# GAT row selection: one-hots compared directly in transposed form, in pairs, and 18 of 64 columns instead of 15 on TensorE

## The chip, the cores and the metric

One Trainium2 chip, one core. The metric is device time in microseconds (us) of one execution; lower is better. The kernel before has a median of 15645.96 us over 3 runs (15641.89 to 15653.43).

## What is computed

Two graph layers on 12500 nodes (32 features) and 412500 edges sorted by destination. The first is an edge network with a segment maximum. The second is three graph attention (GAT) layers one behind the other, and each is, cut to what matters:

```python
h = (x @ W.T).reshape(n, heads, ch)
a_s = (h * att_s[None]).sum(-1)
a_d = (h * att_d[None]).sum(-1)
logits = leaky_relu(a_s[src] + a_d[dst], neg_slope)
m = segment_max(logits, dst)
ex = exp(logits - m[dst])
denom = segment_sum(ex, dst)
alpha = ex / (denom[dst] + 1e-16)
out = segment_sum(alpha[:, :, None] * h[src], dst) + bias
```

The change concerns `h[src]` and `a_s[src]`: for each of 412500 edges, a row of a table of 12500 nodes has to be fetched.

## The kernel before

**Tiling.** Each of the 128 partitions holds COLS = 3223 consecutive edges, so a column is 128 edges, one for each partition. A GAT layer walks the columns in NB = 50 blocks of CB = 64 columns, plus a tail of 23. Two buffers, `slotg[k]` with k = 0 and 1, take the blocks in turn. A table row is ROW = 36 floats: two halves of HW = 18, each a constant 1.0, 16 features and an attention logit; without the two constants it is FG = 34 floats.

**Two ways to fetch a column.** Of the 64 columns of a block, PG = 49 are fetched by GpSimd (POOL): one indirect DMA for each column, issued by `gather_one` (L642), whose 128 row numbers lie in `index` in SBUF. The other KG = 15 are fetched by TensorE. The table (98 rows for each partition, 12544 in all) lies in SBUF as `parts`, split into a high and a low half so that the sum of the two is exact. The 98 rows form C2 = 7 groups of C1 = 14. For one column:

1. VectorE compares: `onehot_e` (128 edges x 896 bf16) is 1 where `iota_key` equals the edge's key, a `tensor_scalar` with one number for each partition (L1369, function `ohe`). The edge is on the partition.
2. TensorE turns it: 7 transposes of 128x128 (L856), so that the table's partition is on the partition, the edge in the free dimension.
3. ScalarE copies the result from PSUM into `onehot_t`, fp32r (L988, function `copies`).
4. TensorE multiplies: 7 groups x 2 halves = 14 matmuls with 476 = C1 x FG columns each, summed into one PSUM bank (L870). Each edge then has its group of 14 rows.
5. VectorE picks one of the 14: a multiplication with `onehot_c1` (L1394) and a sum over the 14 (L1401), which in `picked` lie 34 floats apart, into `slotg[k]`.

`before_reuse` gives the waits for the rings: RE = 4 compared one-hots, RT = 2 turned, RS = 4 results in PSUM.

**A block on VectorE** (functions `window`, `blockg`, `columns`): `blockg` of block b waits until the 49 gathers of b have landed (L1435 is the first that needs them), makes logits, running maxima and the inputs of exp (L1435 to L1445), multiplies the 64 rows with their weights (L1453, 128x2176), and runs 34 scans along the columns (L1458). Into this the columns of block b+1 are woven: column 0 ahead of the wait, column 1 ahead of L1453, one more after each 5 scans (SPACE = 5), the rest behind. Then `s_sum` lets SyncE (SP) store the block (L557), and POOL may gather block b+2 into the buffer. The gathers of b+1 lie between, so there is about a block's time of room.

**Queues.** Each engine has its order written out by hand, in loops over pairs of blocks. SP in `one_round`: wait for the gathers of b, load the indices of b+2, wait for the sums and store, load the flags and the destination logits. ScalarE: 3 copies, the exp of a block, the other copies. TensorE: `fetch_block`, with the transposes of column i+1 ahead of the matmuls of column i.

**Around the layers.** In the stage before GAT, POOL gathers one column after another from `x` (L642, `nd_all<-in_x`), while VectorE at its start counts the edges of each node with one-hots (L1142: `tensor_tensor` of two SBUF operands, bf16, one of which repeats one value along its innermost dimension). Between two layers POOL fetches the ends of the nodes' sums (`nd_all<-scan_d`) and scatters `ad_d` (L646), and VectorE finishes the nodes (L1304 to L1323), takes the new table and builds `parts` (L1355 to L1357).

Of the kernel before, what the change touches and what calls it, by code (L numbers as in the profile page):

```python
# [12 lines left out]
F32 = mybir.dt.float32  # L13
# [8 lines left out]
P = 128  # L22
# [4 lines left out]
def gnn_program(nc, x, src, dst, edge, w1, b1, w2, b2, gat, ea1, out):  # L27
# [25 lines left out]
    KG = 15  # L53
# [4 lines left out]
    RE, RT, RS = 4, 2, 4  # L58
    assert NCOL == C1 * C2 and C1 * FG <= 512 and C2 * P <= 1024 and KG >= RS

    def before_reuse(i, n0, ring):


        if i < ring:
            if isinstance(n0, int) and n0 == 0:
                return None
            last = i + ring * ((KG - 1 - i) // ring)
            return n0 - (KG - 1 - last)
        return n0 + (i - ring + 1)
# [27 lines left out]
    flags_d = nc.dram_tensor("flags_d", (2, EP), F32, kind="Internal").ap()  # L97
    src_dv = src_d.rearrange("(p j) -> p j", p=P)
# [8 lines left out]
    with ctx:  # L107
# [14 lines left out]
        onehot_e = [dst_f[:, i * C2 * P // 2:(i + 1) * C2 * P // 2].bitcast(BF16) for i in range(RE - 1)]  # L122
        onehot_e.append(sb("onehot_e3", [P, C2 * P], BF16)[:, :])
        oht = over("onehot_t", dst_at + (RE - 1) * C2 * P * 2, [P, RT, C2 * P], F32R)
        onehot_t = [oht[:, i, :] for i in range(RT)]
        assert (RE - 1) * C2 * P * 2 + RT * C2 * P * 4 <= COLS * 4
        keys = sb("keys", [P, NB, KG], F16)
        c1s = sb("c1s", [P, NB, KG], F16)
        key_b = sb("key_b", [P, 2, KG])
        iota_key = sb("iota_key", [P, C2 * P], F16)  # L130
        iota_c1 = sb("iota_c1", [P, C1], F16)
        ident_b = sb("ident_b", [P, P], BF16)
# [8 lines left out]
        flagb = over("flagb", digit_at + 4 * CB * 4, [P, 2, 2, CB], F32)  # L141

# [36 lines left out]
        picked = xt_sb[:, :, :].rearrange("p a n -> p (a n)")[:, 0:2 * C1 * FG].rearrange("p (a n) -> p a n", a=2)  # L179
# [87 lines left out]
        sel_ps = [psum[:, (2 + i) * 512:(2 + i) * 512 + C1 * FG] for i in range(RS)]  # L267
        oht_ps = [psum[:, (6 + i) * 512:(7 + i) * 512].bitcast(BF16)[:, 0:C2 * P] for i in range(2)]
# [76 lines left out]
        s_ohe = sem("s_ohe")  # L345
        s_oht = sem("s_oht")
# [38 lines left out]

        block = ctx.enter_context(nc.Block())
# [9 lines left out]
        def _(sp):  # L396
# [88 lines left out]
            sp.dma_start(flags_dv[:, 1, :], reset[:, :]).then_inc(s_flagd, 16)  # L485
            sp.wait_ge(s_xscat, 16 * NCOL)
# [30 lines left out]
            sp.wait_ge(s_flagd, 32)  # L517

            for l in range(3):

# [11 lines left out]
                for k in range(2):  # L532
                    if l == 0:
                        sp.wait_ge(s_xs[k], 16 * CB * ROUNDS + (16 * TAIL if k == 0 else 0))
                    else:
                        sp.wait_ge(s_g[l - 1][k], 16 * PG * ROUNDS + (16 * TAIL if k == 0 else 0))
                    load_index(k, k * CB, CB)
                    load_flags(k, k * CB, CB)

# [29 lines left out]
                with sp.Fori(0, ROUNDS - 1) as r:  # L569
                    for k in range(2):  # L570
                        one_round(k, r * (2 * CB) + k * CB, (r + 1) * (16 * PG), r * 2 + (done + k + 1), CB)
# [10 lines left out]
        def _(pool):  # L582
# [15 lines left out]
            step(pool.iota(iota_ki, pattern=[[1, C2 * P]], base=0, channel_multiplier=0))  # L598
# [131 lines left out]
        def _(pe):  # L730
# [36 lines left out]

            def block0(k, use, base, blocks, n, attrs=None):
# [78 lines left out]
            def fetch_block(n0):  # L847


                def transposes(i):  # L850
                    pe.wait_ge(s_ohe, n0 + (i + 1))
                    past = before_reuse(i, n0, RT)
                    if past is not None:
                        pe.wait_ge(s_ohc, past)
                    for c in range(C2):
# [4 lines left out]
                transposes(0)  # L860
                for i in range(KG):
                    if i + 1 < KG:
                        transposes(i + 1)
# [13 lines left out]
            for l in range(3):  # L877
                for q in range(len(QUARTERS)):
                    table(l, q)
                first = l * NB * KG  # L880
                fetch_block(first)
                fetch_block(first + KG)
                with pe.Fori(1, ROUNDS) as r:
                    for k in range(2):
                        fetch_block(r * (2 * KG) + (first + k * KG))
# [3 lines left out]
        def _(act):  # L889
# [76 lines left out]
            for l in range(3):  # L966
# [14 lines left out]
                def copies(n0, columns):  # L981

                    for i in columns:
                        act.wait_ge(s_oht, n0 + (i + 1))
# [3 lines left out]
                        act.activation(onehot_t[i % RT], oht_ps[i % RT], ACT.Copy).then_inc(s_ohc, 1)  # L988

                first = l * NB * KG  # L990
                copies(first, range(KG))
                for b in range(2):
                    copies(first + (b + 1) * KG, range(3))
                    exps(done + b + 1, CB)
                    copies(first + (b + 1) * KG, range(3, KG))
                with act.Fori(1, ROUNDS - 1) as r:
                    for k in range(2):
                        copies(r * (2 * KG) + (first + (k + 1) * KG), range(3))
                        exps(r * 2 + (done + k + 1), CB)
                        copies(r * (2 * KG) + (first + (k + 1) * KG), range(3, KG))  # L1000
                copies(first + (NB - 1) * KG, range(3))
                exps(done + NB - 1, CB)
                copies(first + (NB - 1) * KG, range(3, KG))
# [10 lines left out]
        def _(dve):  # L1014
# [178 lines left out]
            flat = [dst_f[:, i * NB * KG:(i + 1) * NB * KG] for i in range(3)]  # L1193
# [4 lines left out]
            link(stt(keys[:, :, :].rearrange("p b j -> p (b j)"), flat[0], float(P), flat[1], ALU.mult, ALU.add))  # L1198
            mark(dve.tensor_copy(iota_key[:, :], iota_ki))
            mark(dve.tensor_copy(iota_c1[:, :], iota_i[:, 0:C1]))  # L1200
            mark(dve.tensor_copy(ident_b[:, :], ident[:, :]))
# [136 lines left out]
            for l in range(3):  # L1338
# [13 lines left out]
                heads = [t.rearrange("p (c k) -> p c k", k=HW - 1) for t in (parts[:, 0, :], parts[:, 1, :])]  # L1352
                features = tab[:, 0:NCOL, :].rearrange("p c (h k) -> p (c h) k", h=2)[:, :, 1:HW]
                cut = nd_all[:, 0:NCOL * FG].rearrange("p (c k) -> p c k", k=HW - 1)
# [193 lines left out]
```

## Time and profile before

| | |
|---|---|
| median of 3 runs | 15645.96 us |
| the profiled execution's own time | 15672.05 us |
| its span in the profile | 15670.4 us |
| POOL busy | 12014.3 us, 77% |
| PE (TensorE matmul) busy | 10743.9 us, 69% |
| DVE (VectorE) busy | 8533.7 us, 54% |
| ACT (ScalarE) busy | 2984.7 us, 19% |
| gathers of the GAT blocks (L642, `ringg<-table_d`) | 7419 |
| columns by TensorE | 3 x 50 x 15 = 2250 |

POOL's indirect DMAs are software-issued: busy is the time in which POOL works on one, and between two there is a time called "issue", in which it waits for nothing that the profile shows. PE's busy time comes from modelled ends of pipelined matmuls, so distances from start to start say more than durations. In the rows, the number behind x is a count, `out<-in` names the tensors, and a bracket at the end is idle time ahead of an instruction and what ended it. `PEclk` is the granted TensorE clock as a share of full speed (2.4 GHz).

### The profile page before, as it was taken

How to read it: one execution, taken by the hardware profiler on the slowest of the kernel's cores; microseconds unless marked ns; L12 is line 12 of the kernel's file. 1: busy time of each engine (PE TensorE's matmuls, PEld its weight loads, DVE VectorE, ACT ScalarE, POOL GpSimd, SP SyncE). 2: the span in 40 equal slices, each digit the busy share in tenths (PEclk: the TensorE clock that was granted, in tenths of full speed). 3: DMA queues.
4: the chain of work that ended last, by engine and by line, in shares of the span. 5: the costliest groups of instructions: out<-in, count | busy, mean ns of one | idle time of the engine just before them, and what ended most of it. 6: DMA issues, size and time to landing. Idle time of an engine off the chain costs nothing.

```text
span 15670.4 us, 183486 instructions
## 1 busy us (share of the span) xinstructions
PE 10743.9 (69%) x60398; PEld 8480.2 (54%) x60398; DVE 8533.7 (54%) x19151; ACT 2984.7 (19%) x4125; POOL 12014.3 (77%) x11562
## 2 busy tenths in 40 slices
PE   2310499954443588888885588888884688888883
PEld 2210255532322477777774477777773567777773
DVE  8950133321211466666665466666664466666664
ACT  0000133321221122222221122222221122222221
POOL 8887777777776777777777777777777777777777
PEclk9999755555555799999997799999997799999996
DMA  4011345533332111111111111111111111111111
GB/s 168 12 39 26 72 101 106 111 74 78 67 79 53 22 35 35 38 35 35 35 35 33 24 35 35 35 35 35 35 38 29 24 35 35 35 37 36 35 35 31
DMA packets 608677, 741.07 MB, mean 47 GB/s; under 512 B 279987, under 2 KB 515331, under 8 KB 569285
## 3 DMA queue, kind: packets, MB, share of 16 engines
q1 hardware_dynamic: 194595, 431.49, 10.6%
q0 software_dynamic: 373296, 252.19, 10.0%
q10 hardware_dynamic: 40688, 56.23, 1.0%
q8 instruction: 44, 0.72, 0.0%
q14 instruction: 54, 0.44, 0.0%
HBM read 384.85 MB, written 354.20 MB: 47 GB/s over the span
## 4 chain that ended last, share of the span: by engine, by line
POOL 75%; issue 23%; DMA 1%; PE 0%; DVE 0%; POOLq 0%; SPq 0%; ACT 0%; DVEq 0%
POOL ringg L642 47%; POOL nd_all L642 25%; POOL ad_d L646 2%; DMA nd_all<-in_x,index 1%; POOL xd_d L646 1%; POOL xs_d L663 0%; PE psum L801 0%; PE psum L791 0%; DMA prev_i<-in_dst 0%; DVE ringg L1458 0%; PE psum L780 0%; POOL index L639 0%; DVE ringg L1231 0%; DMA scan_d<-ringg 0%; DMA ring<-xs_d 0%
## 5 line engine op out<-in xcount | busy, mean ns | idle before, releaser
L642 POOL DMA_INDIRECT ringg<-table_d,index x7419 | 7403.1, 998 | 2262.4 <-issue 2262.4
L870 PE MATMUL psum<-parts,onehot_t 128*128 128x476 f32 x31500 | 7611.1, 395 | 1506.0 <-ACT onehot_t L988 1506.0
L870 PEld LDWEIGHTS psum<-parts,onehot_t 128*128 128x128 f32 x31500 | 5992.5, 196 | 2364.9 <-ACT onehot_t L988 866.7
L642 POOL DMA_INDIRECT nd_all<-in_x,index x3223 | 3763.0, 1168 | 976.1 <-issue 964.4
L988 ACT ACTIVATE onehot_t<-psum 128x896 fp32r<-128x896 bf16 x2250 | 2033.8, 917 | 5530.6 <-PE psum L856 5502.4
L1401 DVE TENSOR_REDUCE ringg<-xt_sb 128x34 f32<-128x476 f32 x2250 | 2357.8, 1048 | 0.4
L1394 DVE TENSOR_TENSOR xt_sb<-psum,h_sb 128x476 f32<-128x476 f32 x2250 | 1445.5, 642 | 1467.2 <-PE psum L870 1438.0
L780 PE MATMUL psum<-ident,ring 128*96 128x128 f32 x3224 | 786.2, 397 | 1717.5 <-DMA ring<-xs_d 1717.5
L780 PEld LDWEIGHTS psum<-ident,ring 128*96 128x96 f32 x3224 | 603.5, 210 | 1773.3 <-DMA ring<-xs_d 865.0
L1458 DVE TENSOR_TENSOR_SCAN ringg<-ex,sumc,ringg 128x64 f32<-128x64 f32 (+1 forms) x5202 | 1372.2, 331 | 5.4
L1215 DVE COPY same_b<-same 128x64 f32 (+2 forms) x51 | 10.6, 207 | 2256.7 <-DMA ringg<-xd_d 2256.7
L925 ACT ACTIVATE xt_sb<-psum 96x512 f32<-96x512 f32 x806 | 478.0, 593 | 3620.1 <-PE psum L780 3619.1
L856 PE MATMUL psum<-ident_b,dst_f 128*128 128x128 bf16 x12600 | 995.1, 221 | 180.2 <-DVE dst_f L1369 180.2
L856 PEld LDWEIGHTS psum<-ident_b,dst_f 128*128 128x128 bf16 x12600 | 712.1, 98 | 591.4 <-issue 380.1
L801 PEld LDWEIGHTS psum<-w_sb,h_sb 128*128 128x128 f32 x3224 | 687.2, 300 | 627.3 <-issue 626.2
L1435 DVE TENSOR_TENSOR lg<-ringg,adb 128x128 f32<-128x128 f32 x153 | 57.4, 375 | 1733.2 <-DMA ringg<-table_d,index 1666.9
L801 PE MATMUL psum<-w_sb,h_sb 128*128 128x64 f32 x3224 | 822.5, 408 | 109.9 <-DVE maxc L1235 109.9
L1369 DVE TENSOR_SCALAR dst_f<-iota_key,key_b 128x896 bf16<-128x896 f16 x1800 | 883.5, 491 | 0.1
L1231 DVE TENSOR_TENSOR_SCAN ringg<-reset_b,maxc,psum 128x64 f32<-128x64 f32 (+1 forms) x1632 | 391.4, 321 | 899.6 <-PE psum L801 899.6
L791 PE MATMUL psum<-xt_sb,w_sb 96*64 96x256 f32 x3224 | 833.0, 613 | 0.2 <-ACT xt_sb L925 0.2
L1142 DVE TENSOR_TENSOR ringg<-iota_b,digits 128x2048 bf16<-128x2048 bf16 (+1 forms) x404 | 804.6, 2033 | 6.9
L753 PE MATMUL psum<-ringg 128*128 128x98 bf16 x3223 | 299.9, 282 | 651.1 <-DVE ringg L1142 651.1
(210 smaller groups left out, 4261.2 us busy)
## 6 DMA issues: line engine op xcount, KB each, us to landing
scan_d<-ringg SPq DMA_DIRECT2D x150, 1152.0 KB, 4.8
ringg<-table_d,index POOLq DMA_INDIRECT x7419
xd_d<-ringg ACTq DMA_DIRECT2D x1, 51568.0 KB, 150.4
nd_all<-in_x,index POOLq DMA_INDIRECT x3223
xs_d<-nd_all POOLq DMA_DIRECT2D x50, 1024.0 KB, 4.2
ringg<-xd_d SPq DMA_DIRECT2D x50, 1024.0 KB, 10.9
ring<-xs_d SPq DMA_DIRECT2D x50, 1024.0 KB, 12.1
scan_d<-ringg SPq DMA_DIRECT2D x50, 1024.0 KB, 4.6
```

The lines of the kernel that those rows point to most:

```text
L642: pool.indirect_dma_start(out=rows, out_offset=None, in_=table, in_offset=bass.IndirectOffsetOnAxis(ap=index, axis=0)).then_inc(signal, 16)
L780: last = pe.transpose(t_ps[i % 2][0:3 * D, q * P:(q + 1) * P], slot0[k][:, GW * i + j, :], ident[:, :])
L791: last = pe.matmul(h_ps[g % 2][h * HID:(h + 1) * HID, 0:2 * P], w1_sb[:, :], xt_sb[0:3 * D, g % 2, 2 * h * P:2 * (h + 1) * P], start=True, ...
L801: last = pe.matmul(v_ps[:, j:j + 2, :], h_sb[:, g % 2, q * P:(q + 1) * P], w2_sb[:, :], start=True, stop=True)
L856: last = pe.transpose(oht_ps[i % RT][:, c * P:(c + 1) * P], onehot_e[i % RE][:, c * P:(c + 1) * P], ident_b[:, :])
L870: last = pe.matmul(sel_ps[i % RS], onehot_t[i % RT][:, c * P:(c + 1) * P], parts[:, part, c * C1 * FG:(c + 1) * C1 * FG], start=c + part = ...
L988: act.activation(onehot_t[i % RT], oht_ps[i % RT], ACT.Copy).then_inc(s_ohc, 1)
L1142: last = tt(rows[:, 0:n, :], iota_b[:, 0:values].unsqueeze(1).broadcast_to([P, n, values]), digits[:, d, 0:n].unsqueeze(2).broadcast_to([P ...
L1369: ts(onehot_e[i % RE], iota_key[:, :], key_b[:, m, i:i + 1], None, ALU.is_equal).then_inc(s_ohe, 1)
L1394: tt(mine, prod, onehot_c1[:, k, i, :].unsqueeze(2).broadcast_to([P, C1, FG]), ALU.mult).then_inc(s_pick, 1)
L1401: dve.reduce_sum(slotg[k][:, PG + i, :].rearrange("p (h k) -> p h k", h=2)[:, :, 1:HW], picked[:, i % 2, :].rearrange("p (c h k) -> p h k ...
L1458: last = dve.tensor_tensor_scan(rows[:, :, c], ex[:, 0, h, 0:n], rows[:, :, c], sumc[:, c:c + 1], ALU.mult, ALU.add)
```

## The change

The one-hot is no longer made with the edge on the partition and then turned; it is compared in turned form at once. For that each column's 128 keys must lie in the free dimension, the same on all partitions. So the keys of all 900 columns (50 x 18) are turned once by TensorE (8 transposes), stored to DRAM (`keys_d`) and, block by block, loaded broadcast to all partitions (18 x 128 f16, 4608 bytes for each partition; `keyb`, SP's queue). `iota_key` now numbers table rows down the partitions. The compare is a `tensor_tensor` of two SBUF operands, f16 in and bf16 out, over two columns (2 x 896 elements). ScalarE widens a pair from SBUF to fp32r; TensorE's transposes are gone; a pair takes 28 matmuls into two banks; pick and sum work on pairs (2 x 476). `parts` is ordered (group, half, feature, row of 14), so the 14 candidates lie side by side. TensorE fetches 18 columns of a block (9 pairs), POOL 46. The ring sizes, in pairs, are 3, 2, 3.

```diff
-    KG = 15
+    KG = 18
+    KP = KG // 2
     PG = CB - KG
...
-    RE, RT, RS = 4, 2, 4
+    RE, RT, RS = 3, 2, 3
...
+            sp.wait_ge(s_keyt, KT)
+            whole = NB * KG // P
+            sp.dma_start(keys_d[0:whole * P, :].rearrange("(m q) p -> q m p", q=P),
+                         keys_t[:, 0:whole, :]).then_inc(s_keyd, 16)
+            sp.dma_start(keys_d[whole * P:NB * KG, :], keys_t[0:NB * KG - whole * P, whole, :]).then_inc(s_keyd, 16)
             sp.wait_ge(s_xscat, 16 * NCOL)
...
+                def load_keys(b, k):
+                    part = keys_d.rearrange("(b i) p -> b (i p)", i=KG)[bass.ds(b, 1), :]
+                    sp.dma_start(keyb[:, k, :, :].rearrange("q i p -> q (i p)"),
+                                 part.broadcast_to([P, KG * P])).then_inc(s_keyb[l][k], 16)
...
-                def one_round(k, j0, gathered, blocks, n1):
+                def one_round(k, j0, gathered, blocks, n1, keys=None, compared=None):
+                    if keys is not None:
+                        sp.wait_ge(s_ohb, compared)
+                        sp.sem_inc(s_past, 1)
+                        load_keys(keys, k)
                     sp.wait_ge(s_g[l][k], gathered)
...
-            step(pool.iota(iota_ki, pattern=[[1, C2 * P]], base=0, channel_multiplier=0))
+            step(pool.iota(iota_ki, pattern=[[P, C2], [0, P]], base=0, channel_multiplier=1))
...
-            def fetch_block(n0):
-                def transposes(i):
...
-                        last = pe.transpose(oht_ps[i % RT][:, c * P:(c + 1) * P],
-                                            onehot_e[i % RE][:, c * P:(c + 1) * P], ident_b[:, :])
-                    last.then_inc(s_oht, 1)
...
+            def fetch_block(n0, k0):
+                for i in range(KP):
                     pe.wait_ge(s_ohc, n0 + (i + 1))
                     past = before_reuse(i, n0, RS)
                     if past is not None:
                         pe.wait_ge(s_pick, past)
+                    for t in range(2):
+                        for c in range(C2):
+                            for part in range(2):
+                                last = pe.matmul(sel_ps[i % RS][:, t, :], onehot_t[:, (k0 + i) % RT, t, c, :],
+                                                 parts[:, part, c * C1 * FG:(c + 1) * C1 * FG],
+                                                 start=c + part == 0, stop=c + part == C2)
                     last.then_inc(s_sel, 1)
...
-                        act.wait_ge(s_oht, n0 + (i + 1))
+                        act.wait_ge(s_ohb, n0 + (i + 1))
...
-                        act.activation(onehot_t[i % RT], oht_ps[i % RT], ACT.Copy).then_inc(s_ohc, 1)
+                        act.activation(onehot_t[:, (k0 + i) % RT, :, :, :], onehot_b[:, i % RE, :, :, :],
+                                       ACT.Copy).then_inc(s_ohc, 1)
...
-                link(ts(cut.bitcast(I32), features.bitcast(I32), -(1 << 12), None, ALU.bitwise_and))
-                link(dve.tensor_copy(heads[0], cut))
-                link(tt(heads[1], features, heads[0].bitcast(F32), ALU.subtract))
+                for h in range(2):
+                    mark(ts(cut[:, :, h, :, :].bitcast(I32), features[:, :, h, :, :].bitcast(I32), -(1 << 12), None,
+                            ALU.bitwise_and))
+                dve.wait_ge(s_v, count[0])
+                link(dve.tensor_copy(parts[:, 0, :], nd_all[:, 0:NCOL * FG]))
+                for h in range(2):
+                    mark(tt(heads[1][:, :, h, :, :], features[:, :, h, :, :], heads[0][:, :, h, :, :].bitcast(F32),
+                            ALU.subtract))
...
-                    ts(onehot_e[i % RE], iota_key[:, :], key_b[:, m, i:i + 1], None,
-                       ALU.is_equal).then_inc(s_ohe, 1)
+                    tt(onehot_b[:, i % RE, :, :, :],
+                       iota_key[:, :, :].unsqueeze(1).broadcast_to([P, 2, C2, P]),
+                       keyb[:, k, 2 * i:2 * i + 2, :].unsqueeze(2).broadcast_to([P, 2, C2, P]),
+                       ALU.is_equal).then_inc(s_ohb, 1)
...
-                        tt(mine, prod, onehot_c1[:, k, i, :].unsqueeze(2).broadcast_to([P, C1, FG]),
+                        tt(picked, prod, onehot_c1[:, k, 2 * i:2 * i + 2, :].unsqueeze(2).broadcast_to([P, 2, FG, C1]),
                            ALU.mult).then_inc(s_pick, 1)
...
-                        dve.reduce_sum(slotg[k][:, PG + i, :].rearrange("p (h k) -> p h k", h=2)[:, :, 1:HW],
-                                       picked[:, i % 2, :].rearrange("p (c h k) -> p h k c", c=C1, h=2),
+                        rows = slotg[k][:, PG + 2 * i:PG + 2 * i + 2, :].rearrange("p a (h k) -> p (a h) k", h=2)
+                        dve.reduce_sum(rows[:, :, 1:HW], picked.rearrange("p a (h k) c -> p (a h) k c", h=2),
                                        X).then_inc(s_row, 1)
```

The weaving of `blockg` is otherwise kept: one pair takes the place that one column had, so pairs 0 to 7 lie ahead of `s_sum` and pair 8 behind. `picked` has one buffer instead of two. The key copy (L1379) and the identity in bf16 go.

## Rows read from the trace of the kernel before

**Rows 1.** The page: busy time and the chain, by engine.

```profile
PE 10743.9 (69%) x60398; PEld 8480.2 (54%) x60398; DVE 8533.7 (54%) x19151; ACT 2984.7 (19%) x4125; POOL 12014.3 (77%) x11562
...
POOL 75%; issue 23%; DMA 1%; PE 0%; DVE 0%; POOLq 0%; SPq 0%; ACT 0%; DVEq 0%
```

**Rows 2.** The page's groups: busy, mean ns, idle before, releaser.

```profile
L642 POOL DMA_INDIRECT ringg<-table_d,index x7419 | 7403.1, 998 | 2262.4 <-issue 2262.4
...
L1435 DVE TENSOR_TENSOR lg<-ringg,adb 128x128 f32<-128x128 f32 x153 | 57.4, 375 | 1733.2 <-DMA ringg<-table_d,index 1666.9
...
L1142 DVE TENSOR_TENSOR ringg<-iota_b,digits 128x2048 bf16<-128x2048 bf16 (+1 forms) x404 | 804.6, 2033 | 6.9
```

**Rows 3.** Lines L642 and L1369 by themselves: duration in ns, min/median/max.

```profile
L642 POOL DMA_INDIRECT ringg<-table_d,index x7419: 941/947/6757, 5286.1 to 15509.3; - x196
...
L1369 DVE TENSOR_SCALAR dst_f<-iota_key,key_b x1800: 431/446/680, 5176.5 to 15447.1; 128x896 bf16<-128x896 f16 x180
```

**Rows 4.** Timeline of one block's weighting: start, duration in us.

```profile
8981.12 2.41 DVE L1453 TENSOR_TENSOR ringg<-ringg,ex 128x2176 f32<-128x2176 f32 x1
8981.57 2.79 POOL L642 DMA_INDIRECT ringg<-table_d,index  x1 [0.31 <-issue]
```

**Rows 5.** Timeline behind a layer's end: VectorE and POOL.

```profile
8564.39 1.09 DVE L1307 TENSOR_TENSOR ring<-nd_all,rden 128x896 f32<-128x896 f32 x1
8564.70 1.60 POOL L642 DMA_INDIRECT nd_all<-scan_d,end_i  x1 [0.30 <-issue]
...
8567.36 1.09 DVE L1313 SCALAR_TENSOR_TENSOR ring<-ring 128x896 f32<-128x896 f32 x1
8567.86 1.41 POOL L642 DMA_INDIRECT nd_all<-scan_d,end_i  x1 [0.30 <-issue]
```

**Rows 6.** L642 in two stretches: length, busy (count), clock, DMA.

```profile
60.00:1040.00 980.00, 842.34 (x436) 1.00 0.20 62
1100.00:1700.00 600.00, 384.22 (x406) 1.00 0.10 24
```

**Rows 7.** VectorE by form: busy, mean ns, idle before.

```profile
L1175 DVE TENSOR_TENSOR same<-dst_f 128x3222 f32<-128x3222 f32 x1 | 3.5, 3516 | 0.0
...
L1069 DVE TENSOR_SCALAR digit_f<-digit_f 128x3223 f32<-128x3223 f32 x1 | 1.8, 1839 | 0.0
...
L1279 DVE TENSOR_REDUCE nt<-ring 128x28 f32<-128x896 f32 x6 | 6.5, 1086 | 0.2
```

**Rows 8.** Timeline of one column on VectorE, woven into the scans.

```profile
8988.05 0.66 DVE L1394 TENSOR_TENSOR xt_sb<-psum,h_sb 128x476 f32<-128x476 f32 x1
...
8988.60 0.47 DVE L1369 TENSOR_SCALAR onehot_e<-iota_key,key_b 128x896 bf16<-128x896 f16 x1
8988.96 1.07 DVE L1401 TENSOR_REDUCE ringg<-xt_sb 128x34 f32<-128x476 f32 x1
...
8989.93 1.34 DVE L1458 TENSOR_TENSOR_SCAN ringg<-ex,sumc,ringg 128x64 f32<-128x64 f32 x5
...
8991.16 0.65 DVE L1394 TENSOR_TENSOR xt_sb<-psum,h_sb 128x476 f32<-128x476 f32 x1
```

**Rows 9.** Ten blocks: PE, PEld, DVE, ACT, POOL busy, clock, DMA.

```profile
9000.00:9640.00 640.00, 547.02 (x3160) 454.93 (x3160) 440.52 (x957) 139.43 (x161) 490.18 (x492) 0.93 0.17 35
```

**Rows 10.** Timeline of TensorE over one column: transposes, then 14 matmuls.

```profile
9002.61 0.39 PEld L856 LDWEIGHTS psum<-ident_b,dst_f 128*128 128x128 bf16 x7 [0.25 <-issue]
...
9002.96 2.88 PEld L870 LDWEIGHTS psum<-parts,onehot_t 128*128 128x128 f32 x14
...
9003.22 0.92 ACT L988 ACTIVATE onehot_t<-psum 128x896 fp32r<-128x896 bf16 x1 [2.56 <-PE psum L856]
...
9006.09 0.39 PEld L856 LDWEIGHTS psum<-ident_b,onehot_e 128*128 128x128 bf16 x7 [0.25 <-issue]
```

**Rows 11.** Timeline: a scatter while `parts` is built.

```profile
5168.09 3.87 POOL L646 DMA_INDIRECT ad_d<-adt,start_i  x1 [0.30 <-issue]
```

**Rows 12.** As Rows 9, around a layer's first blocks.

```profile
5300.00:5420.00 120.00, 58.12 (x325) 48.43 (x326) 51.14 (x110) 15.91 (x19) 91.88 (x93) 0.73 0.14 26
```

More of the change, by code:

```diff
@@ L57, in gnn_program @@
     FG = 2 * (HW - 1)
-    RE, RT, RS = 4, 2, 4
-    assert NCOL == C1 * C2 and C1 * FG <= 512 and C2 * P <= 1024 and KG >= RS
+    RE, RT, RS = 3, 2, 3
+    assert NCOL == C1 * C2 and C1 * FG <= 512 and C2 * P <= 1024 and KG == 2 * KP
+    assert NB * KP % 6 == 0 and 2 * KP % 6 == 0
     def before_reuse(i, n0, ring):
[L64 to L68, printed above, removed]
+        if isinstance(n0, int) and n0 + i < ring:
+            return None
         return n0 + (i - ring + 1)
@@ L121, in gnn_program @@
         dst_f = sb("dst_f", [P, COLS])
[L122 to L127, printed above, removed]
+        onehot_b = over("onehot_b", dst_at, [P, RE, 2, C2, P], BF16)
+        assert RE * 2 * C2 * P * 2 <= COLS * 4
+        KT = -(-NB * KG // P)
+        keys_t = sb("keys_t", [P, KT, P], F16)
         c1s = sb("c1s", [P, NB, KG], F16)
-        key_b = sb("key_b", [P, 2, KG])
-        iota_key = sb("iota_key", [P, C2 * P], F16)
+        iota_key = sb("iota_key", [P, C2, P], F16)
         iota_c1 = sb("iota_c1", [P, C1], F16)
-        ident_b = sb("ident_b", [P, P], BF16)
         index = sb("index", [P, 2, CB], I32)
@@ L266, in gnn_program @@
         before_ps = psum[:, 5 * 512:5 * 512 + 1]
[L267 to L268 removed]
+        sel_ps = [psum[:, (2 + 2 * i) * 512:(4 + 2 * i) * 512].rearrange("p (a n) -> p a n", a=2)[:, :, 0:C1 * FG]
+                  for i in range(RS)]
         flag_ps = psum[0:1, 5 * 512 + 8:5 * 512 + 9]
@@ L344, in gnn_program @@
         s_keys = sem("s_keys")
-        s_ohe = sem("s_ohe")
-        s_oht = sem("s_oht")
+        s_keyf = sem("s_keyf")
+        s_keyp = sem("s_keyp")
+        s_keyt = sem("s_keyt")
+        s_keyd = sem("s_keyd")
+        s_keyb = [[sem(f"s_keyb{l}_{k}") for k in range(2)] for l in range(3)]
+        s_ohb = sem("s_ohb")
         s_ohc = sem("s_ohc")
@@ L384, in gnn_program @@
         s_out = sem("s_out")
+        flat = [dst_f[:, i * NB * KG:(i + 1) * NB * KG] for i in range(3)]
         block = ctx.enter_context(nc.Block())
@@ L766, in _ @@
             pe.matmul(before_ps, upper[:, :], tot[:, :], start=True, stop=True).then_inc(s_bef, 1)
+            pe.wait_ge(s_keyf, 1)
+            for m in range(KT):
+                n = min(P, NB * KG - m * P)
+                pe.transpose(t_ps[m // 4][0:n, m % 4 * P:(m % 4 + 1) * P], flat[2][:, m * P:m * P + n],
+                             ident[:, :]).then_inc(s_keyp, 1)
+            pe.wait_ge(s_keyt, KT)
             def block0(k, use, base, blocks, n, attrs=None):
@@ L979, in exps, with widen @@
                     act.activation(ex[:, :, :, 0:n], ex_in[:, :, :, 0:n], ACT.Exp).then_inc(s_ex, 1)
-                def copies(n0, columns):
-                    for i in columns:
-                        act.wait_ge(s_oht, n0 + (i + 1))
+                def widen(n0, k0, pairs):
+                    for i in pairs:
+                        act.wait_ge(s_ohb, n0 + (i + 1))
                         past = before_reuse(i, n0, RT)
@@ L1197, in _ @@
             digit(flat[0], c1s[:, :, :].rearrange("p b j -> p (b j)"), flat[2], link, C1)
-            link(stt(keys[:, :, :].rearrange("p b j -> p (b j)"), flat[0], float(P), flat[1], ALU.mult, ALU.add))
-            mark(dve.tensor_copy(iota_key[:, :], iota_ki))
+            stt(flat[2], flat[0], float(P), flat[1], ALU.mult, ALU.add).then_inc(s_keyf, 1)
+            mark(dve.tensor_copy(iota_key[:, :, :].rearrange("p c e -> p (c e)"), iota_ki))
             mark(dve.tensor_copy(iota_c1[:, :], iota_i[:, 0:C1]))
-            mark(dve.tensor_copy(ident_b[:, :], ident[:, :]))
+            dve.wait_ge(s_keyp, KT)
+            for m in range(KT):
+                n = min(P, NB * KG - m * P)
+                dve.tensor_copy(keys_t[0:n, m, :], t_ps[m // 4][0:n, m % 4 * P:(m % 4 + 1) * P]).then_inc(s_keyt, 1)
             dve.wait_ge(s_wc, 1)
@@ L1474, in window @@
                     blockg(k, CB, (r + 1) * (16 * PG), r * 2 + (done + k), n1,
-                           lambda wanted: columns(n1, 1 - k, wanted, ahead), use1=(r + (k + 1)) * 16)
-                    columns(n1, 1 - k, range(1 + -(-2 * (HW - 1) // SPACE), KG), ahead)
-                keys_of(0, 0)
-                keys_of(1, 1)
+                           lambda wanted: columns(n1, 1 - k, wanted, use1), use1=(r + (k + 1)) * 16)
+                    columns(n1, 1 - k, range(1 + -(-2 * (HW - 1) // SPACE), KP), use1)
+                c1_of(0, 0)
+                c1_of(1, 1)
                 for i in range(RE):
-                    ohe(first, 0, i)
+                    compare(first, 0, i, 16)
                 dve.memset(slotg[0][:, PG:CB, 0:ROW:HW], 1.0)
-                columns(first, 0, range(KG))
+                columns(first, 0, range(KP), 16)
                 spread_ad(0, CB, 16, done, first=True)
```

99 lines of the change are left out of this document (50 added, 49 removed).

## The prediction

> **What bounds the kernel now.** First the page: POOL is the busiest engine (77%), and the chain that ended last is POOL's 75% and "issue" 23% [rows 1]. Then the costliest groups: the 7419 gathers of the GAT blocks take 7403.1 us of POOL, and ahead of each lie 0.305 us of issue; VectorE on its side waits 1667 us in all for gathers at L1435 [rows 2]. So a block costs POOL 49 x (0.998 + 0.305) = 63.8 us, 150 of them 9577 us, and neither TensorE nor VectorE sets the pace. Third, what a gather costs when nothing is in its way: the median is 947 ns, not the mean's 998 [rows 3], so 1.252 us from start to start. The 7419 gathers therefore contain 7403.1 - 7419 x 0.947 = 377 us in which something holds them.
>
> What holds them is in the timelines. L1453, a multiplication of two SBUF operands, ends at 8983.53; the gather that started inside it takes 2.79 us, and ends 0.83 us behind it [rows 4]. The same with an operation of 1.09 us: L1307 ends 0.78 us into a gather, which takes 1.60 instead of 0.95, and L1313 ends 0.59 us in, which costs 0.46 us [rows 5]. In all three the hold is the end of VectorE's operation, counted from the gather's start, less 0.13 us. It looks as if the gather reads its indices 0.13 us in and can't while a two-input operation runs. At the kernel's start this is a bulk effect: 436 gathers beside the counting one-hots take 842.3 us, 1.932 each, against 0.946 where VectorE is idle [rows 6]. That is some 430 us for about 404 operations of 2.03 us [rows 2], 1.06 us each, and these are bf16 `tensor_tensor` compares like the one that the change brings into the block.
>
> **The change, part by part.**
>
> *Gathers removed.* 3 x 50 x 3 = 450 times 1.252 us: -563 us.
>
> *The old compare goes.* It is a one-input operation, 0.446 us [rows 3]. Of the 377 us of holds, L1453 has 150 x (2.79 - 0.95) = 276 by its row [rows 4], and stays. The other 100 belong to the 2250 old compares and to a few short operations at a block's head. Bounds 0 and -100; I take -85, as there are far more compares than others.
>
> *The new compare comes, 1350 times.* First its duration, since no 16-bit operation with two dense inputs is in the trace. Upper end: L1142, 2048 and 1568 elements in 2.03 us on average, one element in 1.04 ns behind 0.15 us of start, gives 1792 elements 2.01 us. But L1142 repeats one value along its innermost dimension. Lower end: the old compare's rate, 2 x 0.446 less one start = 0.74 us. Two inputs halve the rate for f32: 3222 elements take 3.516 us, with one input 1.839 [rows 7]. The old compare runs at twice that one-input rate (0.446 - 0.15 = 0.3 us for 896 at most). Half of it for a second input is 0.52 ns for each element: 1792 x 0.52 + 0.15 = 1.09 us. I take that, as both operands and the output are 16-bit with step 1.
>
> Then the hold h of one such compare. Nothing if it falls between two index reads; at most 1.09 - 0.13 = 0.96 us. If compares fall evenly over the gathers' 1.252 us, a hit has a chance of 0.96/1.252 and costs half of 0.96: 0.37 us. But they don't fall evenly, as a hold ties the gathers to the compare's end. While VectorE is behind, a pair and five scans have a period of their own. A column's starts give 0.55 for the pick, 0.36 for the compare, 0.97 for the sum, 1.23 for the scans, each 0.1 below its duration [rows 8]. For a pair the pick grows by 476 x 1.04 ns to 1.14 us, the sum over neighbours takes what 896 in a row take, 1.09 [rows 7], and 56 more, 1.15, the compare 1.09. Period: 1.04 + 0.99 + 1.05 + 1.23 = 4.31 us. Behind a compare's end reads come after 1.25, 2.50 and 3.76 us, and the next compare runs from 3.22 to 4.31: the third read is held by 0.55 us, and so each time. I take five of nine pairs at 0.55 and four, paced by TensorE, at 0.34, a bit under the even value: 0.46. 1350 x 0.46 = +617 us, with 0.25 and 0.72 as ends (the locked value for a period 0.17 us longer is 0.72).
>
> *VectorE's own time.* 15 x 1.88 = 28.2 us of a block go, 9 x 3.08 = 27.7 come; it stays at 44 us of work in a block of 63 [rows 9]. Cover: its 10 us of waiting in each block. With a compare of 2.01 us it would have 52, still under POOL.
>
> *TensorE.* 14 matmuls take 3.13 us up to the next transposes, with a wait of 0.25 in it [rows 10], so 28 take 6.0 to 6.3, and 9 pairs 54 to 57 us, where 15 columns took 15 x 3.48 = 52.2. POOL's 46 gathers with all holds take longer. ScalarE: 0.92 us for 896 [rows 10] becomes 1.7 for 1792, 15 us in a block, beside 28 matmuls. In the first blocks of a layer TensorE's clock is 0.73 on average [rows 12], and 55 us become some 70, once for each layer, against two blocks of gathers: 0 to 10 us each, taken as 0.
>
> *Setup, table, queues.* Eight transposes, eight copies and two stores lie behind VectorE's node indices and ahead of SP's wait for the x scatter, which waits for POOL anyway: 0. `parts`: a one-input operation of 1.9 us holds a scatter by 2.9 us together with its neighbour [rows 11]; the reordered reads may double this: +2 us in each layer, +6. SP: the new wait for the compares of block b stands ahead of that for its gathers, but they end with pair 5 of the window before, ahead of a `s_sum` that SP has already waited for: 0. 590 KB of keys for each block add 9 GB/s to 35 [rows 9]: 0. Their next reader is a block away.
>
> Sum: -563 - 85 + 617 + 6 = -25 us on 15672.05 us of the profiled execution, and the same on the median, 26 us lower: 15621 us. The break-even is h = 0.48 us.
>
> **Rivals.**
>
> *The new compare holds nothing.* The Trainium skill ("SBUF — State Buffer", section "Who interferes with whom") infers that a `tensor_tensor` does not stall software-issued DMA, since it takes only the read side of the pair of ports shared with GpSimd and descriptors need the write side. As a mechanism of this kernel: only -563 - 85 + 6 = -642 us would be left, 15004 us. For it: the new compare might lock differently at its higher rate. Against it: rows 4, 5 and 6, with f32 and bf16. By that rule the fourth term of the sum would be 0; the trace disagrees with it for the gather's index read. Chance 0.08.
>
> *The holds lock high: slower.* The mechanism is the third term alone. In the case above h depends on the period: from 3.76 us (h near 0) it grows one for one up to about 4.7 us (0.9). If the period is over 4.24 us for all nine pairs the change loses; at 4.48 us, h = 0.72, it is 1350 x 0.72 = 972 instead of 617: +330 us, 15976. For it: the period of 4.31 is already near. Against it: TensorE's pairs come each 6.1 us, and behind a compare's end reads at 5.01 and 6.26 us just miss a compare from 5.0 to 6.1. This is one case with the forecast, whose spread has both signs: together 0.81.
>
> *The compare runs at one element a cycle,* 2.01 us. By rows 6 it then costs 1.06 us each: 1350 x 1.06 = 1431 in place of 617, +789: 16435 us. For it: L1142. Chance 0.08.
>
> *TensorE becomes the bound,* if widening and matmuls don't overlap: 9 x (6.1 + 1.7) = 70 us for a block, +7 us x 150: about 16700. Against it: two turned pairs in the ring. Chance 0.03.
>
> **How the numbers follow.** A measurement of this kernel can tell 0.2%, 31 us, from no change. In the main case (0.81) h within 0.02 of 0.48 gives "same", below it faster, above it slower. The forecast lies at 0.46; even placing (0.37) speaks for faster, locking (0.55 and more) for slower. I give 0.34 faster, 0.21 same, 0.26 slower, and with the other cases 0.42, 0.21, 0.37. The main case's own range is h from 0.25 to 0.72: 15340 to 15976 us. The range given reaches 15320 to 15950, for 8 in 10, with the tails beyond it among the two outer cases.
>
> **What would show it.** Right: 6969 gathers with a median of 947 ns and a mean above 998, up to 1.06; many of 1.2 to 1.9 us that end 0.8 us behind a compare; the compare at 1.09 us; a block at 63.5 us; POOL still without waits but "issue". Wrong: a compare at 2.0 us; a gather that starts in a compare and takes 0.95 us; POOL waiting for `scan_d` stores; the matmuls of L870 back to back without a gap through a whole block.

## The result and the profile after

The changed kernel takes 15957.51 us (median; 15932.74 to 15981.96), the kernel before 15649.69 over four runs: a ratio of 1.0197, 95% interval 1.0177 to 1.0217. It is slower by 308 us (whether by more than 2% the interval leaves open), where 25 us faster was forecast, and 7.5 us beyond the top of the range. The profiled execution has a span of 15930.4 us, 260 more than before.

The page of the changed kernel, busy time by engine, the chain by engine, and the groups that answer to [rows 2, 3, 7, 8] (busy, mean ns of one, idle before and what ended it):

```profile
PE 11141.7 (70%) x50956; PEld 9051.3 (57%) x50956; DVE 8358.8 (52%) x16314; ACT 3264.6 (20%) x3225; POOL 12411.4 (78%) x11112
...
POOL 76%; issue 22%; DMA 1%; PE 0%; DVE 0%; POOLq 0%; ACT 0%; SPq 0%; DVEq 0%
...
L667 POOL DMA_INDIRECT ringg<-table_d,index x6969 | 7796.4, 1119 | 2123.7 <-issue 2123.7
...
L1008 ACT ACTIVATE onehot_t<-onehot_b 128x1792 fp32r<-128x1792 bf16 x1350 | 2300.1, 1704 | 5434.9 <-PE psum L890 3771.8
L1429 DVE TENSOR_TENSOR xt_sb<-psum,h_sb 128x952 f32<-128x952 f32 x1350 | 1533.8, 1136 | 926.8 <-PE psum L890 908.8
...
L1437 DVE TENSOR_REDUCE ringg<-xt_sb 128x68 f32<-128x952 f32 x1350 | 1534.3, 1137 | 0.3
L1470 DVE TENSOR_TENSOR lg<-ringg,adb 128x128 f32<-128x128 f32 x153 | 57.5, 376 | 2735.0 <-DMA ringg<-table_d,index 2669.0
L1404 DVE TENSOR_TENSOR onehot_b<-iota_key,keyb 128x1792 bf16<-128x1792 f16 x1350 | 1462.4, 1084 | 0.1
```

POOL still sets the end and still waits for nothing but issue. 450 gathers are gone, yet the 6969 that are left take 7796.4 us of POOL where 7419 took 7403.1 [rows 2]: 1.119 us each. VectorE waits 1000 us longer for them than before (L1470: 2669.0 us, L1435: 1666.9), so it is not VectorE that is late. The compare, pick and sum have the durations worked out ahead: 1.084, 1.136 and 1.137 us.

Line L667 by itself, min/median/max in ns, to set beside [rows 3]:

```profile
L667 POOL DMA_INDIRECT ringg<-table_d,index x6969: 940/945/6765, 5275.8 to 15769.4; - x200
```

An undisturbed gather is what it was; 7796.4 - 6969 x 0.947 = 1197 us are holds, where there were 377. The timeline of a few pairs shows who holds (start, duration in us; the same functions as in [rows 8]):

```profile
9328.14 0.94 POOL L667 DMA_INDIRECT ringg<-table_d,index  x1 [0.30 <-issue]
9328.98 1.08 DVE L1404 TENSOR_TENSOR onehot_b<-iota_key,keyb 128x1792 bf16<-128x1792 f16 x1
9329.39 1.48 POOL L667 DMA_INDIRECT ringg<-table_d,index  x1 [0.30 <-issue]
...
9331.03 1.34 DVE L1493 TENSOR_TENSOR_SCAN ringg<-ex,sumc,ringg 128x64 f32<-128x64 f32 x5
9331.18 1.00 POOL L667 DMA_INDIRECT ringg<-table_d,index  x1 [0.30 <-issue]
...
9335.39 1.32 DVE L1493 TENSOR_TENSOR_SCAN ringg<-ex,sumc,ringg 128x64 f32<-128x64 f32 x5
9335.53 1.99 POOL L667 DMA_INDIRECT ringg<-table_d,index  x1 [0.30 <-issue]
...
9337.68 1.07 DVE L1404 TENSOR_TENSOR onehot_b<-iota_key,keyb 128x1792 bf16<-128x1792 f16 x1
9337.83 1.75 POOL L667 DMA_INDIRECT ringg<-table_d,index  x1 [0.30 <-issue]
...
9339.73 1.31 DVE L1493 TENSOR_TENSOR_SCAN ringg<-ex,sumc,ringg 128x64 f32<-128x64 f32 x5
9339.88 1.98 POOL L667 DMA_INDIRECT ringg<-table_d,index  x1 [0.30 <-issue]
...
9342.01 1.07 DVE L1404 TENSOR_TENSOR onehot_b<-iota_key,keyb 128x1792 bf16<-128x1792 f16 x1
9342.16 1.74 POOL L667 DMA_INDIRECT ringg<-table_d,index  x1 [0.30 <-issue]
```

A gather that starts inside a compare ends some 0.82 us behind the compare's end (9337.68 + 1.07 = 9338.75, and 9337.83 + 1.75 = 9339.58), as forecast. What was not forecast: the scans hold too. The gather of 9335.53 starts in a row of five and ends at 9337.52, 0.81 us behind the row's end at 9336.71. The gather of 9331.18, which starts as early in its row, takes only 1.00 us: it ends 0.82 us behind the first of the five scans. And the two kinds feed each other: from 9335.53 to 9339.88 is one period of a pair and its scans, 4.35 us, and only two gathers fit in it, held by 1.05 and 0.80 us, where 3.5 would fit unheld.

That gives a way to count over the whole trace: each gather of a GAT block that takes over 0.97 us is put down to the VectorE instruction whose end lies 0.82 us (within 0.06) ahead of the gather's end. The sums of (duration - 0.947 us), in us, with the number of gathers in brackets, for all kernels below. The lines named are those of the kernel before and of e4; the changed kernel, e2, e6 and e7 have L1488 and L1493 for them, e1, e3, e5 and e8 L1490 and L1495:

| kernel | compare | weighting (L1453) | scans (L1458) | other | all |
|---|---|---|---|---|---|
| before | 34 (279) | 263 (150) | 61 (449) | 23 | 377 |
| changed | 682 (1037) | 307 (150) | 193 (1017) | 30 | 1197 |
| e1, table numbers in PSUM | 0 | 257 (150) | 388 (929) | 18 | 645 |
| e5, weights in PSUM | 628 (1011) | 0 | 290 (891) | 29 | 934 |
| e2, exponentials in PSUM | 592 (977) | 0 | 0 | 32 | 606 |
| e6, e2 with six scans | 776 (1018) | 0 | 0 | 22 | 779 |
| e7, e2 with seven scans | 529 (736) | 0 | 0 | 27 | 537 |
| e3, both in PSUM | 0 | 0 | 0 | 21 | 0 |
| e4, before with e2's edit | 17 (133) | 0 | 0 | 18 | 16 |
| e8, e3 with the digits in PSUM | 0 | 0 | 0 | 20 | -1 |

"All" is the sum over all gathers, those a few ns below 0.947 us too, so a row's parts exceed it by up to some 20. The account of the change is then: 450 gathers fewer, -563; new compares +682, old ones -34; scans +132; weighting +44; other +7. That is +268 against a span that grew by 260.

The scans' column is not all of the long kind. In the changed kernel 259 of its gathers end with the last scan of a row of five (134 us) and three with the last of a row of 34, behind a layer's last full block (17 us). The other 756 or so end with an earlier scan of their row and lose some 0.05 us each (42 us). At the same start, 0.14 to 0.17 us into the row, both happen; what decides between them no run shows.

The old compare reads one SBUF tensor, and yet its column is not noise. In the kernel before:

```profile
9004.78 0.44 DVE L1369 TENSOR_SCALAR dst_f<-iota_key,key_b 128x896 bf16<-128x896 f16 x1
9004.98 1.06 POOL L642 DMA_INDIRECT ringg<-table_d,index  x1 [0.30 <-issue]
```

Again the gather ends 0.82 us behind. All 250 gathers that start 0.10 to 0.25 us into such a compare are held. It costs little (34 us in all) because the compare is over 0.45 us after it starts.

### The profile page after: what moved, and what is told of

The parts are those of the page before. It is cut to its first block, busy times and chain, and to the rows that moved or that the text cites. A ratio compares the mean times of both kernels' runs of the same rounds, so it can differ in the third digit from the quotient of the medians.

```text
span 15930.4 us, 153641 instructions
## 1 busy us (share of the span) xinstructions
PE 11141.7 (70%) x50956; PEld 9051.3 (57%) x50956; DVE 8358.8 (52%) x16314; ACT 3264.6 (20%) x3225; POOL 12411.4 (78%) x11112
## 4 chain that ended last, share of the span: by engine, by line
POOL 76%; issue 22%; DMA 1%; PE 0%; DVE 0%; POOLq 0%; ACT 0%; SPq 0%; DVEq 0%
POOL ringg L667 48%; POOL nd_all L667 25%; POOL ad_d L671 2%; DMA nd_all<-in_x,index 1%; POOL xd_d L671 1%; POOL xs_d L688 0%; PE psum L833 0%; PE psum L823 0%; DMA fix<-scan_d,fe_i 0%; DVE ringg L1493 0%; DMA prev_i<-in_dst 0%; POOL index L664 0%; PE psum L812 0%; DVE ringg L1257 0%; DMA scan_d<-ringg 0%
## 5 line engine op out<-in xcount | busy, mean ns | idle before, releaser
L890 PE MATMUL psum<-parts,onehot_t 128*128 128x476 f32 x37800 | 8523.1, 389 | 1592.8 <-ACT onehot_t L1008 1592.8
L667 POOL DMA_INDIRECT ringg<-table_d,index x6969 | 7796.4, 1119 | 2123.7 <-issue 2123.7
L890 PEld LDWEIGHTS psum<-parts,onehot_t 128*128 128x128 f32 x37800 | 7340.7, 195 | 2774.7 <-ACT onehot_t L1008 1654.0
L667 POOL DMA_INDIRECT nd_all<-in_x,index x3223 | 3749.5, 1163 | 975.7 <-issue 964.3
L1008 ACT ACTIVATE onehot_t<-onehot_b 128x1792 fp32r<-128x1792 bf16 x1350 | 2300.1, 1704 | 5434.9 <-PE psum L890 3771.8
L1429 DVE TENSOR_TENSOR xt_sb<-psum,h_sb 128x952 f32<-128x952 f32 x1350 | 1533.8, 1136 | 926.8 <-PE psum L890 908.8
L1437 DVE TENSOR_REDUCE ringg<-xt_sb 128x68 f32<-128x952 f32 x1350 | 1534.3, 1137 | 0.3
L1470 DVE TENSOR_TENSOR lg<-ringg,adb 128x128 f32<-128x128 f32 x153 | 57.5, 376 | 2735.0 <-DMA ringg<-table_d,index 2669.0
L1404 DVE TENSOR_TENSOR onehot_b<-iota_key,keyb 128x1792 bf16<-128x1792 f16 x1350 | 1462.4, 1084 | 0.1
L1493 DVE TENSOR_TENSOR_SCAN ringg<-ex,sumc,ringg 128x64 f32<-128x64 f32 (+1 forms) x5202 | 1374.8, 332 | 5.4
L778 PEld LDWEIGHTS psum<-ringg 128*128 128x128 bf16 x3223 | 256.9, 141 | 693.9 <-DVE ringg L1166 693.9
L999 ACT ACTIVATE ex<-ex_in 128x256 f32<-128x256 f32 x153 | 63.3, 414 | 2505.4 <-DVE ex_in L1480 2505.4
```

Source lines behind the costliest of these rows:

```text
L667: pool.indirect_dma_start(out=rows, out_offset=None, in_=table, in_offset=bass.IndirectOffsetOnAxis(ap=index, axis=0)).then_inc(signal, 16)
L778: last = pe.matmul(count_ps, oh_hi[k][:, j, :], oh_lo[k][:, j, :], start=first and j == 0, stop=final and j == n - 1, skip_group_check=True)
L890: last = pe.matmul(sel_ps[i % RS][:, t, :], onehot_t[:, (k0 + i) % RT, t, c, :], parts[:, part, c * C1 * FG:(c + 1) * C1 * FG], start=c + ...
L1008: act.activation(onehot_t[:, (k0 + i) % RT, :, :, :], onehot_b[:, i % RE, :, :, :], ACT.Copy).then_inc(s_ohc, 1)
L1404: tt(onehot_b[:, i % RE, :, :, :], iota_key[:, :, :].unsqueeze(1).broadcast_to([P, 2, C2, P]), keyb[:, k, 2 * i:2 * i + 2, :].unsqueeze(2) ...
L1429: tt(picked, prod, onehot_c1[:, k, 2 * i:2 * i + 2, :].unsqueeze(2).broadcast_to([P, 2, FG, C1]), ALU.mult).then_inc(s_pick, 1)
```

## The experiments

Theory A: a gather waits, when it reads its indices, for a VectorE operation that reads two SBUF operands. Rival B: gathers are slower since VectorE is busy, or by the keys' broadcast loads. Rival C: the scans don't hold. Theories L and E are on how often a compare hits: by L its hold is locked to the period of a pair and its scans, by E compares fall evenly over the gathers' time. Rival F, for the last run, is that another wait takes the place of the holds.

**e1: the compare reads its table numbers from PSUM.** All else, duration included, is as changed.

```diff
+        iota_ps = t_ps[1][:, 64:512].bitcast(F16).rearrange("p (c e) -> p c e", c=C2)
...
+                mark(dve.tensor_copy(t_ps[1][:, 64:512], iota_key[:, :, :].rearrange("p c e -> p (c e)").bitcast(F32)))
...
-                       iota_key[:, :, :].unsqueeze(1).broadcast_to([P, 2, C2, P]),
+                       iota_ps.unsqueeze(1).broadcast_to([P, 2, C2, P]),
```

> The changed kernel, but the compare's table numbers are read from PSUM, so the compare has one SBUF input instead of two; all else is as changed. Theory A (a gather waits for a VectorE operation that reads two SBUF operands when the gather reads its indices): the 1350 compares hold nothing, so the 682 us that gathers ending 0.82 us behind a compare cost in the changed kernel's trace go to 0; compare still 1.09 us; about 15957 - 680 = 15280 us, within 100 for what the other holds do when the phases shift. Theory B (the gathers are slower because of the keys' broadcast loads or because VectorE is busy at all, whatever it reads): no change, 15950 us. If a PSUM operand makes the compare run at one element a cycle, 2.0 us, A still expects no holds by it, and 9 more us of VectorE work in a block, which its waits cover.

Measured: 15365.03 us. The page of e1, its gathers and its compare:

```profile
L668 POOL DMA_INDIRECT ringg<-table_d,index x6969 | 7244.7, 1040 | 2123.7 <-issue 2123.7
...
L1406 DVE TENSOR_TENSOR onehot_b<-psum,keyb 128x1792 bf16<-128x1792 f16 x1350 | 1462.4, 1084 | 0.1
```

The compare has the very same 1462.4 us, and holds nothing. B is out: VectorE is as busy and the keys are loaded as before. The gain of 592 us is 90 less than the compares' 682, as scans now catch part of the gathers that the compares let go: 388 us instead of 193, of which 357 are by rows of five to their end. The weighting gives back 50 (257 instead of 307).

**e2: the exponentials in PSUM**, so that the weighting and the scans have one SBUF operand each.

```diff
-        ex = sb("ex", [P, 2, 2, CB])
+        ex = t_ps[0][:, 0:4 * CB].rearrange("p (a h j) -> p a h j", a=2, h=2)
```

> The changed kernel, but ScalarE writes the exponentials to PSUM; the weighting multiplication and the 34 scans then have one SBUF operand each. Theory A: the holds by the multiplication (307 us in the changed kernel's trace) and by the scans (193 us) go: 15957 - 500 = 15460 us, and the compares' share stays between 1350 x 0.37 = 500 and 1350 x 0.6 = 810 us instead of 682, so 15280 to 15590. Theory C (only the compare is new, and the scans never hold): only the multiplication's 307 us go, 15650 us.

Measured: 15323.97 us. Its gathers:

```profile
L667 POOL DMA_INDIRECT ringg<-table_d,index x6969 | 7205.2, 1034 | 2123.7 <-issue 2123.7
```

Both kinds of holds are gone, and the compares' share fell to 592. That is 136 us better than A's single figure of 15460, and inside its range.

**e5: only the weights in PSUM.** The scans' factor stays in SBUF.

```diff
-                    act.activation(ex[:, :, :, 0:n], ex_in[:, :, :, 0:n], ACT.Exp).then_inc(s_ex, 1)
+                    act.activation(ex[:, 0, :, 0:n], ex_in[:, 0, :, 0:n], ACT.Exp)
+                    act.activation(exw[:, :, 0:n], ex_in[:, 1, :, 0:n], ACT.Exp).then_inc(s_ex, 1)
...
-                    weights = ex[:, 1, :, 0:n].rearrange("p h j -> p j h").unsqueeze(3).broadcast_to([P, n, 2, HW - 1])
+                    weights = exw[:, :, 0:n].rearrange("p h j -> p j h").unsqueeze(3).broadcast_to([P, n, 2, HW - 1])
```

> The changed kernel, with only the weights of the multiplication in PSUM (one more, shorter exp instruction for each block); the factor of the scans stays in SBUF. Theory A: the multiplication's 307 us of holds go, the scans' stay and take over some: 193 to 300 us. 15957 - 307 + 50 = 15700 us. Theory C (scans don't hold by themselves): holds that end with a scan vanish together with the multiplication, 15460 us as with both in PSUM.

Measured: 15586.08 us (15548.18 to 15664.19 over 10 runs, wider than any other kernel here; the profiled one, which the table counts, took 15659.87). Its gathers:

```profile
L668 POOL DMA_INDIRECT ringg<-table_d,index x6969 | 7533.4, 1081 | 2123.7 <-issue 2122.8
```

The scans hold 290 us without the weighting: C is out. The time is 114 us under the figure expected, 40 for the profiled execution; why this kernel's time spreads, no run shows. The compares' share is 628 here, against 682 with the weighting's holds and 592 with neither: so 54 of the 90 us that it fell by in e2 come with the weighting's holds and not with the scans'. The compare right behind the weighting shows it, with a mean hold of 0.80 us in the changed kernel and 0.44 in e5.

**e3: both in PSUM**, the edits of e1 and e2 together.

> Both edits at once: table numbers and exponentials in PSUM. Theory A: of 1197 us of holds at most 50 are left; 6969 gathers at 1.252 us; 15957 - 1150 = 14800 us, and a block takes 58 us, which TensorE's 9 pairs at 6.1 us (55 us) still fit. If TensorE bounds instead, POOL waits for stores and the block is 60 us or more: 15100 us. Theory B: 15950 us.

Measured: 14715.83 us, ratio to before 0.9403 (0.9387 to 0.9418). Its page, the chain by engine and the gathers:

```profile
POOL 57%; issue 19%; PE 12%; DVE 6%; DMA 5%; ACT 1%; POOLq 0%; SPq 0%; DVEq 0%
...
L668 POOL DMA_INDIRECT ringg<-table_d,index x6969 | 6600.0, 947 | 2123.6 <-issue 2109.9
```

And its busy times over ten blocks (columns as in [rows 9]):

```profile
9000.00:9630.00 630.00, 606.06 (x2765) 520.54 (x2764) 462.12 (x834) 172.10 (x110) 476.42 (x505) 0.99 0.23 49
```

6969 gathers at 0.947: no hold is left, where A allowed for 50 us, and the time is 84 us below its 14800. The fear of 15100 us with TensorE as the bound did not come true. TensorE is busy for 606 of 630 us and is now in the chain with 12%: this is where the next limit lies.

**e4: the kernel before with e2's edit.**

> The kernel before, with the exponentials in PSUM. Theory A: of its 377 us of holds those by the multiplication (263) and by scans (61) go, 15650 - 325 = 15325 us; what is left is the one-input compare's 34 us and the short operations. Theory B: 15650 us.

Measured: 15296.43 us, ratio 0.9771 (0.9755 to 0.9787). Its gathers:

```profile
L642 POOL DMA_INDIRECT ringg<-table_d,index x7419 | 7041.3, 949 | 2260.8 <-issue 2260.8
```

Two kernels nearly without holds, e4 and e3, differ by the 450 gathers and 16 us of holds: 15296 - 14716 = 580, against 563 + 16. The first term of the sum is confirmed, and once nothing holds the gathers the change is worth 3.8% (580 of 15296).

**e6 and e7: six and seven scans between two pairs**, on e2, where only the compare holds.

```diff
-                SPACE = 5
+                SPACE = 6
```

(7 in e7.)

> The changed kernel with the exponentials in PSUM (15324 us; there only the compare holds, 592 us in 1350), and six scans between two pairs instead of five. Theory L (the hold is locked to the period of a pair and its scans, period less 3.76 us, as long as that is below about 0.9): the period grows from 4.33 to 4.57 us, so the hold of the pairs that the scans pace goes from 0.57 to 0.81 us each: about 5 x 0.24 x 150 = +180 us at most, 15450 to 15500 us. Theory E (compares fall evenly over the gathers' time): 0.37 us each for every spacing, no change, 15320 us.

> As the run before, with seven scans between two pairs: period about 4.82 us. Theory L: the third index read behind a compare's end, at 3.76 us, now comes ahead of or right at the next compare's start (4.82 - 1.09 = 3.73), which lets it pass, and the fourth at 5.01 comes behind its end: the scan-paced pairs hold next to nothing. 4 x 0.5 x 150 = 300 us less, 15020 to 15200 us, faster than with five or six scans. Theory E: 15320 us.

Measured: 15515.49 us with six, 15261.90 us with seven, against 15323.97 with five. With six, the timeline:

```profile
9426.28 1.08 DVE L1404 TENSOR_TENSOR onehot_b<-iota_key,keyb 128x1792 bf16<-128x1792 f16 x1
9426.42 1.76 POOL L667 DMA_INDIRECT ringg<-table_d,index  x1 [0.30 <-issue]
...
9428.33 1.55 DVE L1493 TENSOR_TENSOR_SCAN ringg<-psum,sumc,ringg 128x64 f32<-128x64 f32 x6
9428.48 0.94 POOL L667 DMA_INDIRECT ringg<-table_d,index  x1 [0.30 <-issue]
9429.73 0.94 POOL L667 DMA_INDIRECT ringg<-table_d,index  x1 [0.30 <-issue]
9430.84 1.08 DVE L1404 TENSOR_TENSOR onehot_b<-iota_key,keyb 128x1792 bf16<-128x1792 f16 x1
9430.98 1.76 POOL L667 DMA_INDIRECT ringg<-table_d,index  x1 [0.30 <-issue]
```

Period 4.56 us, exactly three gathers, one of them held by 1.76 - 0.95 = 0.81, where 4.56 - 3.76 gives 0.80. Counted by a compare's place behind the weighting, in the five places that scans pace, the mean hold is 0.68, then 0.80 to 0.81 us, and 99% or more are held; with five scans it is 0.45, then 0.56 to 0.57 in the next three, again 99% or more. With seven, 43 to 57% are held in the first four places, and the mean is 0.34 to 0.49: not locked, but not free either. So L holds for five and six (the time with six is 15 us above its range of 15450 to 15500), and for seven only its direction: the lock breaks, but the phases then drift through the compare and hold as an even spread does, 0.37 or somewhat more. The gain is 62 us where L gave 120 to 300. The same work with one more scan between the pairs costs 191 us. E, no change for any spacing, is out.

**e8: e3, and the digits of the edge counting in PSUM**, as f32.

```diff
-        digits = sb("digits", [P, 2, OH], BF16)
+        digits = h_ps[0][:, 256:256 + 2 * OH].rearrange("p (d j) -> p d j", d=2)
```

> Table numbers and exponentials in PSUM (14716 us), and the digits that the edge counting at the kernel's start compares with in PSUM too, as f32. Theory A, in another stage: the 402 bf16 compares there hold the gathers from x by some 430 us; they stop, POOL gets through its first gathers sooner, and unless another wait takes its place the whole gain stays: 14716 - 430 = 14290 us. Theory F (POOL then waits for VectorE's node indices or the later stage for TensorE): less than half of it, above 14500 us.

Measured: 14292.49 us, ratio to before 0.9125 (0.911 to 0.9141). In the first stretch of [rows 6], L668 of this kernel:

```profile
60.00:1040.00 980.00, 736.15 (x773) 1.00 0.25 74
```

773 gathers at 0.952 us in the 980 us in which there were 436 at 1.932 [rows 6], beside counting compares of the same length (2.033 us each in [rows 2]):

```profile
L1167 DVE TENSOR_TENSOR ringg<-iota_b,psum 128x2048 bf16<-128x2048 bf16 (+1 forms) x404 | 803.0, 2029 | 7.0
```

The edit also makes the digits f32 instead of bf16, which no run separates from the move; in e1 the type stayed and the holds went all the same. Of the 430 us expected, 423 arrive at the end: F is out. e8 is the fastest of all kernels here, 8.7% faster than before and 10.4% than the changed one.

## Why the prediction was wrong

**Right:** what bounds the kernel, and that POOL stays the bound without a new wait; the mechanism of the hold and its size to 0.01 us, though an operation need not have two SBUF inputs to hold, and a row of scans can let a gather go before its end; the gathers' -563 (e3 against e4); the compare's 1.09 us (1.084), pick (1.14: 1.136) and sum (1.15: 1.137); that TensorE and VectorE have room. Two of its signs missed: the gathers' mean is 1.119 us, above the 1.06 that it allowed, and a block costs POOL 46 x (1.119 + 0.305) = 65.5 us instead of 63.5.

**The step that failed** is "The old compare goes", with "I take -85": the list of what held the gathers before. It put down the 100 us beside L1453 to the old compares and a few short operations, since the compares are many. By the count, 34 us were the compares'; 61 were the scans', which stayed, and grew to 193. The error is 51 us in the term itself and 132 in a term that the sum did not have. [Rows 8] could have shown it: scans in a row read two SBUF operands too. In the kernel before they held 449 gathers by 0.14 us each, nearly all of which started over 1.05 us into a row of 1.34 and met only its last scan. In the changed one a hold by a compare puts the next index read early into the scans, and a hold by a row to its end puts the next one into a compare. e1 and e5 show that the holders depend on each other: the scans hold 388 us instead of 193 without the compares' holds, and 290 without the weighting's.

**A size:** h was 0.46 and is 682/1350 = 0.505, +65 us. For the locked pairs the working was right: period 4.31 forecast, 4.33 to 4.35 seen, hold 0.55 forecast, 0.54 to 0.59 counted for the second to fourth compare behind the weighting; the first has 0.80. Those paced by TensorE were taken at 0.34, "a bit under the even value"; counted they are 0.28 to 0.55. **Another:** the weighting was to stay as it is and holds 2.05 us each instead of 1.75, +44. Together: the forecast had 617 - 85 = 532 us for the holds, the count has 682 + 44 + 132 - 34 = 824. The 292 us between them cover the 285 between the forecast (-25) and the growth of the span (260).

**The rivals:** "The holds lock high" gave 15976 us, and 15957.51 was measured. That agreement is luck. This rival needed h = 0.72, 972 us of compares' holds, from a period of 4.48 us; the period is 4.33, h is 0.505, and what fills the gap is the scans and the weighting, which it took as unchanged. "Holds nothing" rested on an inference of the Trainium skill ("SBUF — State Buffer", section "Who interferes with whom") that a `tensor_tensor` leaves software-issued DMA alone; the term it would set to 0 is the third of the sum, not the fourth. The gathers beside L1404 disagree: 1037 of them are held. The same section's other rule, that an operation with two SBUF inputs contends with a GpSimd instruction that reads SBUF, agrees with e1, e2, e3 and e8. "One element a cycle" and "TensorE the bound" did not occur. The chances gave "same" and "faster" 0.63 together, and the time lies in the 0.37 given to "slower".

## What to carry to other kernels

Where POOL's gathers are the bound, price each VectorE operation by what it reads as well as by its duration. With two SBUF operands it stops a gather's index read until it ends, and a row of short ones can act as a single long one. Moving one small operand (a table of numbers, weights, digits) to PSUM took the hold away at no cost in duration: compare 1.084 us either way, counting compare 2.033 and 2.029. A single SBUF operand does not by itself rule a hold out, as the old compare shows. List all holders of the kernel before first, each with its count, and only then add a new one. Two periodic streams that block each other can lock, and then the hold comes from the period and not from chance: at 4.33 and 4.56 us they did, at 4.80 not. A change that looked like a loss of 2% was a gain of 3.8% with another cost on top.

## What the hardware showed that was not expected

- Scans of 0.33 us each, with two SBUF operands, can hold a gather until the end of their row (9335.53: 1.99 us) or only until the end of the scan that it met (9331.18: 1.00 us). With their factor in PSUM they never hold one (e2, e3).
- A compare with a single SBUF tensor, f16 in and bf16 out, holds a gather too (9004.98: 1.06 us); moving an operand was not tried there.
- A 16-bit compare of 1792 elements takes 1.084 us with both inputs in SBUF and with one in PSUM. The Trainium skill ("VectorE: DVE Perf Modes", section "The perf-mode tier table") has a `tensor_tensor` with any PSUM operand at one element a cycle; by that it would take some 2.0 us, an estimate from that table. The measurement decides.
- What a weighting costs is set by where the gather starts in it. It takes 2.41 us in the kernel before, in the changed one and in e1. The gather that it holds starts on average 0.53, 0.24 and 0.57 us behind its start; 2.41 less this and less the 0.13 us of the prediction gives 1.75, 2.04 and 1.71, and the holds counted are 263, 307 and 257 us over 150: 1.75, 2.05 and 1.71. One of the changed kernel:

```profile
9518.01 2.41 DVE L1488 TENSOR_TENSOR ringg<-ringg,ex 128x2176 f32<-128x2176 f32 x1
9518.16 3.09 POOL L667 DMA_INDIRECT ringg<-table_d,index  x1 [0.30 <-issue]
```
